# Attention with the softmax exponential in two halves, one for each head, and a spill of the row sums halfway through the keys

**Profiler page.** How to read it: one execution, slowest core, us unless ns; L and a number is a source line. 1 busy time by engine, 2 the same in 40 slices (tenths; PEclk the granted TensorE clock), 3 DMA queues, 4 the chain that set the end, 5 groups by cost and what they waited for, 6 DMA issues and landing times.

```text
span 3196.7 us, 30328 instructions; the slowest of 8 cores (3182.4 to 3196.7 us)
## 1 busy us (share of the span) xinstructions
PE 2112.8 (66%) x11919; PEld 860.4 (27%) x12032; DVE 719.1 (22%) x1555; ACT 1060.7 (33%) x641; POOL 59.7 (2%) x80
## 2 busy tenths in 40 slices
PE   6996755555555555555555543379999333599996
PEld 2442212112111111121211111134444111244442
DVE  2332100000000000000000034423333644333336
ACT  0000466666666666666666611100000010000000
POOL 1000000000000000000000000000000000000000
PEclk9998999999999999999999976689999766799998
DMA  6755999900000000000000020022222200122221
GB/s 83 103 69 76 112 108 110 106 1 1 1 1 1 1 1 0 1 1 1 1 0 1 1 79 20 7 79 79 79 79 79 100 20 13 53 79 79 79 71 62
DMA packets 48007, 146.80 MB, mean 46 GB/s; under 512 B 2752, under 2 KB 23264, under 8 KB 46848
## 3 DMA queue, kind: packets, MB, share of 16 engines
q0 software_dynamic: 43264, 128.09, 22.3%
q1 hardware_dynamic: 4608, 16.78, 1.4%
HBM read 197.32 MB, written 41.94 MB: 75 GB/s over the span
## 4 chain that ended last, share of the span: by engine, by line
PE 49%; ACT 32%; DVE 8%; issue 6%; DMA 3%; DVEq 1%; ACTq 0%; POOL 0%; SPq 0%; POOLq 0%
ACT s_RC L405 31%; PE s_PS L681 27%; PE s_PS L352 11%; PE s_PS L225 5%; PE s_PS L246 3%; DVE s_RC L504 1%; DMA s_RC<-xfm 1%; PE s_PS L313 1%; DMA s_RC<-xqf 1%; PE s_PS L288 1%; DMA s_RB<-ewb 1%; PE s_PS L301 1%; DVE s_RA L695 1%; DVE s_RC L511 1%; DVE s_tB L513 1%
## 5 line engine op out<-in xcount | busy, mean ns | idle before, releaser
L405 ACT ACTIVATE s_RC<-s_PS,s_cb 128x2048 bf16<-128x2048 f32 x512 | 1007.1, 1967 | 495.2 <-PE s_PS L352 495.2
L681 PE MATMUL s_PS<-s_RB,s_QO 128*128 128x512 bf16 x4008 | 924.9, 391 | 146.4 <-DVE s_gates L637 72.7
L352 PE MATMUL s_PS<-s_QO,s_RA 64*128 64x512 bf16 x2048 | 325.1, 390 | 619.9 <-ACT s_RC L405 618.8
L681 PEld LDWEIGHTS s_PS<-s_RB,s_QO 128*128 128x128 bf16 x4096 | 408.1, 100 | 659.2 <-issue 211.1
L288 PE MATMUL s_PS<-s_RC,s_RB 128*64 128x512 bf16 x2048 | 329.2, 400 | 19.9 <-ACT s_RC L405 19.9
L429 DVE CAST s_QO<-s_PS 128x1024 bf16<-128x1024 f32 x16 | 19.6, 1225 | 1361.3 <-PE s_PS L301 1361.3
L352 PEld LDWEIGHTS s_PS<-s_QO,s_RA 64*128 64x128 bf16 x2048 | 74.6, 94 | 857.0 <-issue 856.8
L301 PE MATMUL s_PS<-s_RC,s_ozb 128*64 128x512 bf16 x2048 | 303.9, 380 | 0.0
L739 ACT ACTIVATE s_tE<-s_tB 128x1 f32<-128x1 f32 x16 | 3.2, 203 | 882.8 <-DVE s_tB L731 882.8
L698 DVE SCALAR_TENSOR_TENSOR s_RB<-s_PS,s_gates,s_RA 128x1024 f32<-128x1024 f32 x128 | 164.2, 1283 | 275.4 <-PE s_PS L681 275.4
L225 PE MATMUL s_PS<-s_RC 128*128 128x512 bf16 x753 | 172.5, 390 | 62.1 <-DMA s_RC<-xfm 35.4
(11 more groups left out here) (75 smaller groups left out, 564.8 us busy)
## 6 DMA issues: line engine op xcount, KB each, us to landing
s_RB<-ewb POOLq DMA_DIRECT2D x32, 2048.0 KB, 9.6
ewb<-ew POOLq DMA_DIRECT2D x16, 2048.0 KB, 172.9
s_RC<-xfm POOLq DMA_DIRECT2D x16, 1024.0 KB, 12.2
s_RC<-xtm SPq DMA_DIRECT2D x16, 512.0 KB, 3.5
y<-s_RC SPq DMA_DIRECT2D x16, 512.0 KB, 2.7
s_RC<-xqf POOLq DMA_DIRECT2D x4, 1024.0 KB, 18.6
s_RC<-wkT POOLq DMA_DIRECT2D x1, 2048.0 KB, 18.2
s_QO<-wvT POOLq DMA_DIRECT2D x1, 2048.0 KB, 28.0
```

The lines of the kernel that those rows point to most:

```text
L352: ins = t.matmul(PS[:, head * 1024 + qc * 512: head * 1024 + (qc + 1) * 512], RA[rows, c * SQ + kc * 128: c * SQ + (kc + 1) * 128], QO[row ...
L405: sc.activation(P[:, 0:2048], PS[:, 0:2048], AF.Exp, bias=cb3[:, :], scale=0.125).then_inc(sE, 1)
L681: ins = t.matmul(PS[:, pb + jh * 512: pb + (jh + 1) * 512], QO[:, dc * TOK + t_i * 128: dc * TOK + (t_i + 1) * 128], wbuf(par)[:, dc * 102 ...
```

**Starting point.**

| | before |
|---|---|
| time, median of 2 | 3196.31 us (3194.88 to 3197.74) |
| profiled execution, its own time | 3198.23 us |
| span of its slowest core | 3196.7 us (all cores 3182.4 to 3196.7) |
| mean granted TensorE clock, by core | 0.921 to 0.923 |
| busy, whole span: PE / PEld / DVE / ACT / POOL | 2112.8 / 860.4 / 719.1 / 1060.7 / 59.7 us |
| chain that ended last: PE / ACT / DVE | 49% / 32% / 8% |
| 1000 to 1900 us (attention): PE / ACT busy, clock | 505.64 / 573.90 us, 0.95 |
| 1900 to 2220 us (layer norm, router, first experts): PE busy, clock | 190.61 us, 0.78 |

**Reference program.**

```python
# x: (4, 4096, 1024) f32, 16 heads of 64, 16 experts, top 6
q = (x @ Wq.T).reshape(N, S, H, hd).transpose(0, 2, 1, 3)   # k, v alike
energy = jnp.einsum('nhqd,nhkd->nhqk', q, k)
attn = jax.nn.softmax(energy / jnp.sqrt(jnp.float32(hd)), axis=3)
out = jnp.einsum('nhql,nhld->nhqd', attn, v)
x = layernorm(x + out)
# mixture of experts, dense: every expert on every token
probs = softmax(x @ router_w.T + router_b); top_p, top_i = top_k(probs, 6)
for e in range(16):
    moe = moe + x @ expert_w[e] * gate[:, e:e + 1]
x = layernorm(x + moe / acc + EPS * sum(top_p))
```

**Change tried.** The exponential of a key tile becomes two instructions of 1024 columns, one for each head. The scores of a head wait only for that head's half of the exponential before it, and each half of the exponential waits only for its head's scores. Z is no longer gathered over all 32 key tiles: after tile 15 VectorE copies it from PSUM to a tile zsp, tile 16 starts a new sum, and the copy at the end of the pair becomes an addition of zsp. The order of TensorE's instructions stays as it was.

```diff
+    zsp = RC[:, 14336:16384].bitcast(dt.float32)
...
-                    t.wait_ge(sE, exp_need)
                     for head in range(2):
+                        t.wait_ge(sE, max(0, exp_need - 1 + head))
                         rows = slice(head * 64, (head + 1) * 64)
...
+                    if zl[0] == NKT // 2:
+                        ve_need = spill_vc[p]
...
-                            ins = emit_z(t, c, kcp, kcp == 0, False)
+                            ins = emit_z(t, c, kcp, kcp % (NKT // 2) == 0, False)
...
+                    if zl[0] == NKT // 2 - 1:
+                        def fspill(v, sn=ctV.v):
+                            v.wait_ge(tV, sn)
+                            v.tensor_copy(zsp[:, :],
+                                          PS[:, 3072:4096]).then_inc(vE, 1)
+                        q("vector", fspill)
...
+                    sc.wait_ge(tS, s_done - 1)
+                    sc.activation(P[:, 0:1024], PS[:, 0:1024], AF.Exp,
+                                  bias=cb3[:, :], scale=0.125).then_inc(sE, 1)
                     sc.wait_ge(tS, s_done)
-                    sc.activation(P[:, 0:2048], PS[:, 0:2048], AF.Exp,
+                    sc.activation(P[:, 1024:2048], PS[:, 1024:2048], AF.Exp,
                                   bias=cb3[:, :], scale=0.125).then_inc(sE, 1)
                 q("scalar", fse)
-                csE.v += 1
+                csE.v += 2
...
+                v.wait_ge(vE, sv)
                 v.tensor_copy(QO[:, c * TOK + qc0: c * TOK + qc0 + 1024],
                               PS[:, 2048:3072])
-                ins = v.tensor_copy(zs[:, :], PS[:, 3072:4096])
+                ins = v.tensor_tensor(zs[:, :], PS[:, 3072:4096], zsp[:, :],
+                                      ALU.add)
```

More of the change, by code:

```diff
@@ L278, in build @@
     fvz_cnt = {}
+    spill_vc = {}
     pv_cnt = {}
@@ L397, in build @@
                         z_cnt[(p, kcp)] = ctV.v
+                    if zl[0] == NKT // 2 - 1:
[4 more added lines that the diff above has]
+                        q("vector", fspill)
+                        cvE.v += 1
+                        spill_vc[p] = cvE.v
                 def fse(sc, s_done=s_done, kc=kc,
@@ L425, in build, with fve @@
             pvz_done = ctV.v
-            def fve(v, c=c, qc0=qc0, pvz_done=pvz_done):
+            def fve(v, c=c, qc0=qc0, pvz_done=pvz_done, sv=spill_vc[p]):
                 v.wait_ge(tV, pvz_done)
+                v.wait_ge(vE, sv)
                 v.tensor_copy(QO[:, c * TOK + qc0: c * TOK + qc0 + 1024],
                               PS[:, 2048:3072])
-                ins = v.tensor_copy(zs[:, :], PS[:, 3072:4096])
+                ins = v.tensor_tensor(zs[:, :], PS[:, 3072:4096], zsp[:, :],
+                                      ALU.add)
                 ins.then_inc(vE, 1)
```

**Outcome.** The edit saved 8.8% of the run time.

The changed kernel took 2919.49 us (median of 11 runs, 2912.06 to 3118.57) against 3196.67 us before (median of 10 runs, 3194.88 to 3282.1). The ratio is 0.9121, with a 95% interval of 0.9110 to 0.9132. That is 277 us less by the medians, and 281 us by the ratio. In some executions of every kernel here the cores of one die (four of the eight), or of both, show a lower granted clock and the time is some per cent longer (five of the 11 after and two of the 10 before); they are in the medians but not in the ratios, and the other six after took 2912.06 to 2919.49 us. The forecast was 2875 us, with 2825 to 2965 us as the range.

The account below looks back on a forecast made before the run. The prediction took attention to be bound by a loop between ScalarE's exponential and TensorE's score matmuls; saving about 0.69 us in each of 512 steps gave 3196 - 353 + 32 = 2875 us, range 2825 to 2965 us.

Parts of the forecast that it names:

- a loop over two steps: In attention, about 4.3 us over two steps, 2.15 us each; ScalarE alone allows 2.03 to 2.1, TensorE needs about 2.0.
- The terms that the forecast names: Attention loop: hand-over 0.15, each head's scores 0.45, PV 0.45, Z 0.60, hand-over 0.1, two halves 2.03 us.
- The two halves: Two exponentials per attention step, about 2.03 us against 1.97, priced by a ScalarE cast of 1024 columns at 1.01 us.
- The scores of head 1: Score matmuls of one head in the attention loop, ahead of PV, taken as about 0.45 us.
- The scores of head 0 with the hand-over to ScalarE: Next tile's scores in the attention loop, about 0.45 us, then a hand-over of 0.1 us before the two halves.
- the 0.60 us of Z: Z's place in the attention loop, between PV and the next tile's scores of head 0, taken as 0.60 us.
- PV's 0.45 us: PV's place in the attention loop, between scores of head 1 and Z, taken from start to start as 0.45 us.
- lose their overlap: Score matmuls on TensorE, split by head, should take about 0.45 us each, where S took 0.54 from start to start.
- The pairs' ends: Ends of the 16 attention pairs give back 2 us each, 32 us, including a mostly covered spill copy of 1.2 us.
- hidden in longer steps: At the pairs' ends, transposes and copies of Z were hidden before the change; part of the 32 us given back.
- Slower by the clock: Rival in attention: TensorE busy about 90%, granted clock falling to 0.62; chance of slower 0.03.
- Its price of 3330 us at a clock of 0.62: In attention, TensorE's 2.0 us a step would become 3.2 us, and the kernel's time about 3330 us.

**Why the prediction was right, and where it was off.**

**The main cause.** The kernel became 277 us faster because the scores of one head are now made while ScalarE works on the exponential of the other: of 1500 us of attention, 495 us had been ScalarE's idle time before the exponential, and 150 us of it are left. Against these 345 us stand 77 us more for the exponential itself, (2.12 - 1.97) x 512, which leaves 268 of the 276 us that attention lost. That it is this overlap was shown by taking away the separate waits alone, with the exponential still in two instructions: 3324.5 us, slower than the kernel before (ratio 1.0375). With the scores waiting by halves but the exponential waiting for both heads it was 3264.1 us, still slower. With both kinds of separate waits it is 2915 us in the run taken beside these (2919.5 by the median of all). Splitting costs by itself, and this one kind of separate wait alone wins back less than half of that. The other kind alone (the exponential by halves, the scores waiting for all) wasn't tried.

**The shape of the forecast held.** It said that neither ScalarE nor TensorE alone would set the step, but a loop over two steps: second half ends, scores of head 1, PV, Z, scores of the next tile's head 0, two halves. The trace after shows that loop link by link, each instruction starting when the one before it in the loop lets it. With PV and Z both moved between the scores of the two heads the loop only changes heads and stays as long, and two steps again took 4.47 us.

**The size of the loop was off.** The forecast had 4.3 us for it, 2.15 a step; it measured 4.47, 2.235 a step, and 0.085 x 512 = 44 us is the miss between 2875 and 2919 us. The terms that the forecast names add up to 4.23 us, rounded up to 4.3; unrounded, by the same sum, it would have said about 2857 us, so the rounding was luck. Three terms were too small. The two halves were priced by a ScalarE cast of 1024 columns (1.01 us each, 2.03 in all): an exponential of that size takes 1.11 us, but two in a row start 1.01 us apart, so from start to end they take 2.12 us, 0.09 more. The scores of head 1 were taken as 0.45 us and took 0.52. The scores of head 0 with the hand-over to ScalarE were taken as 0.55 us and took 0.70: they were priced from start to start, though the exponential waits for their end, 0.59 us after the start of a group of two, plus 0.11. One term was too large: the 0.60 us of Z was its duration, and from start to start it took 0.54. PV's 0.45 us held.

The scores are where the split costs TensorE most. The forecast said that they lose their overlap, but the 0.45 us for each head had no row behind it. The four matmuls of both heads had taken 0.54 us from start to start; the two of one head now take 0.52 us, nearly as long, and TensorE's busy time for all score matmuls rose from 325.1 to 599.3 us.

The Trainium skill, on its page "ScalarE: Activation LUTs", section "What ACT_TABLE_LOAD costs", gives an activation with a per-partition bias about 280 ns + 0.833 ns a column, and an overlap of about 93 ns when two follow each other. For 1024 columns that would be 1133 ns, an estimate by that page; the trace has 1114 and 1108 ns and an overlap of 0.10 us (1018.68 + 1.11 against a start at 1019.69). The trace agrees within 2.3%.

**The pairs' ends came out right, in part by luck.** The forecast took 2 us a pair for them, 32 us, for transposes and copies of the row sums no longer hidden by longer steps, and for the spill; they measured 2.1 us, 34 us. The spill cost nothing that could be measured: 2913.7 us without it against 2915.0 with it, and 76.8 us a pair in both. The rest is the clock, which the forecast had not in this term: each pair of the changed kernel starts with 6 to 7 us at half clock, in which the transposes take 1.97 us. The one pair that started at full clock, in the kernel without the spill, took 74.5 instead of 76.8 us, 2.3 us less, and so cost no more beyond its steps than a pair before the change. With Z moved between the scores of the two heads, three pairs that started at full clock were 2.0 us shorter than those with the usual start. The kernel before had half-clock stretches there too. Its idle time in each step hid most of them, and in that sense the forecast's "hidden in longer steps" holds.

**Sum.** Steps: (2.84 - 2.235) x 512 = 310 us less. Pairs' ends: 34 us more. That makes 276 us less, and attention shrank by 276 us. The experts stayed as they were (288.1 against 288.7 us of TensorE in the same 340 us).

**The clock was the right rival to name, and the changed kernel escaped most of it.** Slower by the clock was the strongest way to be wrong, and it had been given little weight. Its price of 3330 us at a clock of 0.62 left out the pairs' ends: 3.2 us for each of 512 steps in place of 1502 us gives 3332 us without them. In the changed kernel TensorE was busy for 91% of attention, as forecast, at a granted clock of 0.95. But with Z moved between the scores of the two heads, so that TensorE had no idle time within a pair's steps at all, four pairs of 16 ran whole at a granted clock of 0.50, 3.92 us a step instead of 2.18, and the kernel took 3093.8 us. The other 12 pairs of that order ran at full clock, so a full TensorE alone doesn't explain it.

**What to carry to other kernels.**

When two engines hand a buffer back and forth and one sits idle meanwhile, split the buffer by something that both engines can finish alone, and give both directions of waiting their own halves: against the kernel with the halves but without separate waits (3324.5 us), one direction alone was worth 60 us here, both together 409. Then look for the loop that is left over two steps, and price it from a start to an end, with the instruction itself and not with one like it. Ask too what the split takes from the engine that had worked on both parts at once: here the two heads' scores took TensorE nearly twice as long apart as together. An order that leaves the array no idle time at all isn't sure to be faster; look at the granted clock in small windows before believing the sum.

**What the runs showed of the hardware.**

- With Z moved between the scores, the clock went to its lower level (1.2 GHz, granted 0.50) at the start of a pair, after TensorE had idled 0.80, 1.35 and 0.42 us around the pair's end, and stayed there for over 100 us in which TensorE was busy for 20.00 of 20 us in nearly every window. It rose again at the next pair's end, some 4 us after TensorE had idled 0.36 us. That happened in four pairs. In nine others of the same trace the clock fell at the start too and was back at full within 8 us, and three pairs started at full clock; the second, third and fourth of the four slow pairs each came right after one of these three. The changed kernel, with the same idle times around its pairs' ends and 0.25 us of idle time in every two steps afterwards, came back to full clock 6 to 7 us after the fall in each pair but the first, where it took some 10. Why four pairs stayed slow isn't shown: no run added idle time to the full order. The Trainium skill, on its page "TensorE: Matmul & The Clock Gate", section "What's actually happening", says that the clock gate follows how busy the array has been lately, and that activity releases it. The nine pairs agree with this; the four don't, since a busy array was not released there, and for them the measurement stands.
- What follows a group of matmuls changes when the next can start. PV and Z each have two matmuls that write the lower half of PSUM's partitions and two that write the upper half. PV starts 0.45 us ahead of Z when Z follows it, but 0.56 us ahead of the next group when a score group follows instead.
- With the halves but no separate waits, TensorE's part of a step differs from the kernel before by a second wait between two pairs of score matmuls, for the same count as the wait just passed. Where TensorE had sat idle at the first wait, the four matmuls took 0.71 us instead of 0.61. At the start of a pair, where it had not (four score matmuls starting at 1095.76 us), they took 0.61 us with the same two waits.
